# Mixing stage: the convolution added to the output projection in PSUM, and two operations given to ScalarE

**Trace summary.** The page is one execution under the profiler, slowest core; times in us unless marked ns, Lnnn a source line. Parts: engine busy times, 40 slices in busy tenths (PEclk is TensorE's granted clock), DMA queues, the critical chain, the costliest instruction groups (busy, mean ns, idle before and its releaser), DMA issues. The chain is left out here.

```text
span 3476.0 us, 48344 instructions
## 1 busy us (share of the span) xinstructions
PE 2951.9 (85%) x16831; PEld 1261.7 (36%) x16831; DVE 2375.2 (68%) x4389; ACT 1788.4 (51%) x2742; POOL 890.6 (26%) x1067
## 2 busy tenths in 40 slices
PE   6883334899999998999999859999999999999998
PEld 2331122344444444444444323333333333333333
DVE  3896432888778877777787546666666666666665
ACT  4662551355555555555555545555555555555554
POOL 0000002344444444444444112221222212222221
PEclk8997665899999999999999979999999999999999
DMA  4214763333323333333333010000000000000000
GB/s 123 93 51 146 195 194 77 59 67 64 64 60 62 62 61 61 62 59 64 62 61 58 12 34 25 25 25 25 25 25 25 25 25 25 25 25 25 25 25 13
DMA packets 81824, 194.52 MB, mean 56 GB/s; under 512 B 23568, under 2 KB 23568, under 8 KB 81456
## 3 DMA queue, kind: packets, MB, share of 16 engines
q1 hardware_dynamic: 81296, 190.00, 23.2%
q10 hardware_dynamic: 288, 1.44, 0.1%
HBM read 101.81 MB, written 80.67 MB: 52 GB/s over the span
## 5 line engine op out<-in xcount | busy, mean ns | idle before, releaser
L1269 ACT ACTIVATE a_probs<-psum 128x516 f32<-128x516 f32 (+5 forms) x1152 | 659.3, 598 | 512.5 <-PE psum L1455 496.5
L1749 ACT ACTIVATE e_gate<-psum,unscale 128x512 f32<-128x512 f32 (+2 forms) x712 | 486.2, 686 | 603.0 <-PE psum L1991 593.3
L1991 PE MATMUL psum<-e_halves,w 128*128 128x512 f16 (+2 forms) x2846 | 727.8, 382 | 18.8 <-ACT e_gate L1749 18.8
L1884 DVE SCALAR_TENSOR_TENSOR e_hidden<-psum,unscale,e_gate 128x512 f32<-128x512 f32 (+2 forms) x711 | 528.1, 745 | 260.1 <-PE psum L1991 193.3
L1339 DVE TENSOR_REDUCE a_maxima<-psum 128x1 f32<-128x512 f32 (+2 forms) x704 | 457.7, 678 | 128.6 <-PE psum L1441 80.0
L1438 PE MATMUL psum<-a_split 96*128 96x512 bf16 (+3 forms) x1536 | 485.7, 341 | 33.7 <-DVE a_maxima L1336 16.4
L1455 PE MATMUL psum<-a_split 99*128 99x258 bf16 (+5 forms) x2304 | 453.9, 279 | 32.9 <-ACT a_probs L1269 28.3
L1991 PEld LDWEIGHTS psum<-e_halves,w 128*128 128x128 f16 (+2 forms) x2846 | 287.6, 107 | 501.7 <-issue 216.9
L2001 PE MATMUL psum<-e_hidden,late 128*64 128x512 f32 (+1 forms) x1048 | 345.2, 630 | 62.9 <-DVE e_hidden L1884 62.5
L1219 POOL TENSOR_SCALAR_AFFINE_SELECT a_probs<-a_probs 128x256 f32<-128x256 f32 x512 | 204.5, 408 | 629.6 <-ACT a_probs L1269 624.9
L1336 DVE CUSTOM_DVE_ANT_0 a_allowed<-psum,a_causal 128x384 f32<-128x384 f32 (+1 forms) x512 | 303.5, 615 | 69.6 <-PE psum L1438 64.3
(11 more groups left out here) (236 smaller groups left out, 3543.0 us busy)
## 6 DMA issues: line engine op xcount, KB each, us to landing
a_split<-scratch_parts SPq DMA_DIRECT2D x192, 128.2 KB, 4.5
scratch_parts<-a_parts SPq DMA_DIRECT2D x32, 577.1 KB, 4.4
a_split<-scratch_parts SPq DMA_DIRECT2D x192, 64.1 KB, 4.7
e_x<-scratch_x SPq DMA_DIRECT2D x17, 513.0 KB, 4.4
e_h<-scratch_h SPq DMA_DIRECT2D x17, 513.0 KB, 5.2
scratch_h<-h SPq DMA_DIRECT2D x16, 513.0 KB, 4.5
scratch_mixed<-o SPq DMA_DIRECT2D x16, 513.0 KB, 4.0
n_h_in<-scratch_h SPq DMA_DIRECT2D x16, 513.0 KB, 4.5
```

The lines of the kernel that those rows point to most:

```text
L1269: act.activation(pr[(2 * at + half) % RING][0:keys, :, 0:n], psum[0:keys, b:b + 2, 0:n], ACT.Exp, scale=HD ** -0.5).then_inc(exps, 1)
L1749: act.activation(gate[y % GATE_RING][0:held, :], bank[A_BANKS[y % 2]][0:held, :], ACT.Silu, scale=chip.unscale[0:held, 0:1]).then_inc(gate ...
L1884: dve.scalar_tensor_tensor(hidden[i][0:held, :], bank[B_BANKS[y % 2]][0:held, :], chip.unscale[0:held, 1:2], gate[y % GATE_RING][0:held, : ...
L1991: ins = pe.matmul(to[0:held, :], weights[:, at:at + held], cut(halves[slot][b], c), start=part == 0, stop=part == 1)
```

**Starting point.**

| what | value |
|---|---|
| median of 3 runs | 3486.24 us (3481.92 to 3489.38) |
| the profiled execution's own time | 3478.25 us |
| its span in the profile | 3476.0 us |
| mean granted TensorE clock | 0.928 |
| TensorE busy | 2951.9 us, 85% |
| VectorE busy | 2375.2 us, 68% |
| ScalarE busy | 1788.4 us, 51% |
| GpSimd busy | 890.6 us, 26% |

**Reference program.**

```python
xr = x @ in_w.T + in_b
xp, res = jnp.split(xr, 2, axis=-1)
xc = conv1d_causal(xp, conv_w, groups=d_model)      # 4 taps, each channel by itself
xconv = xc + conv_b
dA = jnp.exp(xconv @ dt); dB = xconv @ B_w.T
dA_cp = jnp.cumprod(dA, axis=1)
yc = jnp.cumsum(dA_cp * dB, axis=1)
y = concatenate([dB[:, :1], yc[:, 1:] - yc[:, :-1] * dA[:, 1:]], axis=1) @ C_w.T
out = y * silu(res) @ out_w.T + out_b
out = out + xconv
out = (out - mean(out)) * rsqrt(var(out) + 1e-5) * gamma + beta   # over batch and tokens
```

**Patch.** TensorE accumulates two products for an output: an identity times the convolution's result, and the projection as before. ScalarE takes the sum out of PSUM and adds the bias, in VectorE's place. The first tap of the convolution, with its bias, also goes to ScalarE; VectorE keeps the other three taps and the statistics. The order of the work is not changed. The conv buffer is now given back when the output's product is done.

```diff
--- before.py
+++ after.py
@@ -347,7 +347,7 @@
         o_stored = [sem(f"o_stored{k}") for k in range(O_RING)]
         preset, posed, first = sem("preset"), sem("posed"), sem("first")
         names = """embed_ready h_ready mean_ready xc_ready sq_ready var_ready log_ready rstd_ready u_ready
-            res_ready gate_ready xp_summed xp_ready conv_steps xconv_ready dt_ready decay_ready b_ready
+            res_ready gate_ready xp_summed xp_ready first_tap conv_steps xconv_ready dt_ready decay_ready b_ready
             scan_ready bx_ready states_ready carried_ready y_ready c_ready g_ready out_ready o_ready
             stats_ready""".split()
         s = {name: sem(name) for name in names}
@@ -387,6 +387,7 @@
                         load(p + PATCH_RING)
                 elif kind == "take_out":
                     sp.wait_ge(s["o_ready"], p + 1)
+                    sp.wait_ge(first, 26)
                     sp.dma_start(bass.AP(o_dram.tensor, p * (2 * D * TP), [[TP, P], [1, TP]]), o[p % O_RING][:, :])\
                       .then_inc(o_stored[p % O_RING], 16)
             for k in range(H_RING):
@@ -436,6 +437,21 @@
                         act.wait_ge(s["xconv_ready"], x - XP_RING + 1)
                     act.activation(halves(xp[x % XP_RING][:, TAPS:]), product(("xp", x)), ACT.Identity,
                                    bias=chip.v("in_b_p")).then_inc(s["xp_ready"], 1)
+                elif kind == "conv":
+                    act.wait_ge(s["xp_ready"], x + 1)
+                    act.wait_ge(first, 14)
+                    if x >= CONV_RING:
+                        act.wait_ge(s["out_ready"], x - CONV_RING + 1)
+                    act.activation(xconv[x % CONV_RING][:, :], xp[x % XP_RING][:, 1:1 + L], ACT.Identity,
+                                   bias=chip.v("conv_b"), scale=chip.v("tap0")).then_inc(s["first_tap"], 1)
+                elif kind == "take_out":
+                    to = o[x % O_RING]
+                    act.wait_ge(s["out_ready"], x + 1)
+                    if x >= O_RING:
+                        act.wait_ge(s["stats_ready"], x - O_RING + 1)
+                        act.wait_ge(o_stored[x % O_RING], 16 * (x // O_RING))
+                    act.activation(halves(to[:, 1:T]), product(("out", x)), ACT.Identity, bias=chip.v("out_b"))\
+                       .then_inc(s["o_ready"], 1)
                 elif kind == "decay":
                     act.wait_ge(s["dt_ready"], x + 1)
                     if x >= 1:
@@ -483,12 +499,10 @@
                        .then_inc(s["u_ready"], 1)
                 elif kind == "conv":
                     to, got = xconv[x % CONV_RING], xp[x % XP_RING]
-                    dve.wait_ge(s["xp_ready"], x + 1)
-                    dve.wait_ge(first, 14)
-                    dve.tensor_scalar(to[:, :], got[:, 1:1 + L], chip.v("tap0"), chip.v("conv_b"), ALU.mult, ALU.add)\
-                       .then_inc(s["conv_steps"], 1)
+                    dve.wait_ge(s["first_tap"], x + 1)
                     for t in range(1, TAPS):
-                        dve.wait_ge(s["conv_steps"], x * (TAPS - 1) + t)
+                        if t > 1:
+                            dve.wait_ge(s["conv_steps"], x * (TAPS - 2) + t - 1)
                         dve.scalar_tensor_tensor(to[:, :], got[:, t + 1:t + 1 + L], chip.v(f"tap{t}"), to[:, :],
                                                  ALU.mult, ALU.add)\
                            .then_inc(s["conv_steps" if t < TAPS - 1 else "xconv_ready"], 1)
@@ -516,14 +530,7 @@
                     dve.tensor_tensor(halves(g), product(("c", x)), halves(g), ALU.mult).then_inc(s["g_ready"], 1)
                 elif kind == "take_out":
                     to = o[x % O_RING]
-                    dve.wait_ge(s["out_ready"], x + 1)
-                    dve.wait_ge(s["xconv_ready"], x + 1)
                     dve.wait_ge(first, 26)
-                    if x >= O_RING:
-                        dve.wait_ge(o_stored[x % O_RING], 16 * (x // O_RING))
-                    dve.scalar_tensor_tensor(halves(to[:, 1:T]), product(("out", x)), chip.v("out_b"),
-                                             halves(xconv[x % CONV_RING][:, :]), ALU.add, ALU.add)\
-                       .then_inc(s["o_ready"], 1)
                     dve.wait_ge(s["o_ready"], x + 1)
                     for c in range(3):
                         at = x * 18 + 6 * c
@@ -628,7 +635,13 @@
                 elif kind == "out":
                     pe.wait_ge(s["g_ready"], x + 1)
                     slot_free((kind, x))
-                    whole((kind, x), chip.out_w, gate[x % GATE_RING_M][:, :]).then_inc(s["out_ready"], 1)
+                    pe.wait_ge(late_loaded, 32)
+                    to = product((kind, x))
+                    for w, got, n in ((chip.const(C_IDENT), xconv[x % CONV_RING], 0),
+                                      (chip.out_w, gate[x % GATE_RING_M], 1)):
+                        for c in range(2):
+                            ins = pe.matmul(to[:, c, :], w, got[:, c * 512:(c + 1) * 512], start=n == 0, stop=n == 1)
+                    ins.then_inc(s["out_ready"], 1)
                 elif kind == "first" and x in FIRST_PRODUCTS:
                     w, got = {1: (chip.mean, chip.pos[:, 0:1]), 4: (chip.mean, f_sq), 8: (chip.in_r, f_xc),
                               10: (chip.in_p, f_xc), 15: (chip.dt_w, f_conv), 17: (chip.b_w, f_conv),
```

**Outcome.**

| | before | after |
|---|---|---|
| median of 4 executions each | 3487.16 us | 3610.20 us |
| lowest to highest | 3481.92 to 3489.38 | 3605.94 to 3622.70 |
| the profiled execution's own time | 3478.25 us | 3613.22 us |

What follows compares the result with a forecast made beforehand. VectorE was taken to set the pace in the mixing stage. Ten full-swing steps lose about 73 us, four early ones about 18, the clock 18, the last about cancel: 3486 + 109 = 3595 us, range 3558 to 3622 us.

Steps and rivals of the forecast that it cites:

- The mechanism: Mixing stage: ScalarE's first tap queues behind the variance's logarithm and exponential, and VectorE's other three taps wait; slower, chance 0.92.
- the early steps: Mixing stage, four early steps before full swing: claimed to lose about 18 us together.
- the last steps: End of the mixing stage: less work on VectorE and more on TensorE, claimed to about cancel.
- Busy time alone: Mixing stage, per pair: VectorE saves 1.27 and 0.80 us; ScalarE gets two operations of about 1.1 us, TensorE a second product.
- About 24 us from scaling to scaling: Full-swing mixing steps: about 24 us against 14.4 with scans; the others some 21, 23, 18 against 14, 15.5, 13.
- 73 us for ten steps: Mixing stage at full swing: ten steps with longer times from scaling to scaling, claimed to lose about 73 us.
- 18 us for the clock: Ten mixing steps: TensorE idles some 10 us a step, then runs matmuls slower; 1.8 us each, 18 us.
- The other side: Mixing stage: ScalarE takes first taps early, about 5 us per four-pair group gained until TensorE binds, about 3468 us; faster 0.05.

**Why the prediction was right, and where its terms were off.**

The prediction was 3595 us in a range of 3558 to 3622 us; the kernel took 3610.2 us, 123 us more than before where 109 us more were forecast. The mechanism was right; of the terms of the sum, the early steps and the last steps were set too small.

The main cause of the outcome: ScalarE's first tap stands in its queue behind the exponential of the variance of another pair, and VectorE, which until then had done its convolution beside that chain, must stop and wait for it. In the changed kernel these waits come to 153 us. VectorE's work for the next pair begins that much later, and ScalarE and TensorE wait for it in turn. With the tap alone moved ahead in ScalarE's queue, all else left as changed, the kernel took 3515.3 us beside 3505.2 us for the kernel before on the same chip: 10 us slower instead of 123. With only a wait for that exponential added to the kernel before, no work moved, it took 3606.1 us in one execution, 101 us more.

Point by point (a step is the time from one scaling of xc on VectorE to the next; four steps handle a group of four pairs):

- **Busy time alone speaks for the change, the queue's order against it.** This held. VectorE lost 31.7 us of work and the kernel lost 123 us of time. The Trainium skill, "PSUM — Partial Sum Buffer", section "Engine vs sequencer instructions", says that the queues of ScalarE, VectorE and GpSimd are strict FIFO. The trace agrees: the input of one tap had been written by 220.77 us, and the tap ran only at 244.70 us, as the exponential ahead of it in the queue was ending.
- **About 24 us from scaling to scaling in a step with scans, 21, 23 and 18 us in the other three.** Measured from pair 9 on: 25.2, 22.4, 28.0 and 19.9 us, the slower clock in it. The forecast added the clock separately (1.8 us a step); with it the third step, the first of the two with outputs, is the one that was set too short, by 3 us. Just ahead of it TensorE waited 6.2 us for VectorE's gating, which stands behind the convolution, before it came to the products that lead to the outputs; these ran in part at a lower clock (3.78 us where the same product took 1.88 us a little later) and held up the products res and xp behind them. With only the tap given to ScalarE and no identity product, the same wait was there, but the step took 24.5 us, where the forecast with the clock has 24.8. So the missing 3 us go with the two identity products of such a step, some 1.7 us each, for which the forecast had no term in these steps.
- **73 us for ten steps, and 18 us for the clock.** Together 91 us, measured 92.3 us. That the sums meet so closely is in part luck: the third step was set 3 us too short twice, and the first and second steps, six in all, up to 2.0 us too long each. The forecast also took the second step of the kernel before as 14 us, where its trace has 15.1 us. The granted clock over a group of four pairs was 0.82, against 0.97 with the tap moved ahead, and TensorE's busy time for the same products was 67.3 us against 58.4 us, so 8.8 us a group where the forecast had four times 1.8, 7.2 us. The Trainium skill, "TensorE: Matmul & The Clock Gate", section "What's actually happening", has two rates, 1.2 GHz and 2.4 GHz, the lower one after idling. The trace agrees: the eight matmul records of the products res and xp took 5.53 us after an idle time of 13.25 us, and 3.60 us where products came without a gap.
- **18 us for the early steps.** This term was mis-sized: they lost 27.4 us. In one of them 12.4 us were lost (26.4 us instead of 14.1), for there the small operations for the class token stand in the same queues: TensorE waited 9.1 us for a one-column operation of VectorE that is queued behind the convolution, and the next embedding stood behind that and took 3.76 us instead of 1.96, at a lower clock (0.68 granted in this step, 0.88 before).
- **The last steps about cancel.** Mis-sized as well: +5.4 us. In the last four outputs hardly any other work is left: an output takes 3.4 us, the time of its two products on TensorE, where it took 2.6 us of VectorE's work before, and VectorE waits 3.5 us for the first sum and 2.1 us for each of the others. With the identity product and ScalarE's take-out alone, and the tap left on VectorE, these last steps lost the same 5.4 us.
- **The other side: ScalarE early enough, VectorE never waits, and about 5 us a group gained until TensorE binds.** The order speaks against it, said the prediction, and so it was. But the price put on it, some 18 us gained, was wrong. When ScalarE was made early enough, VectorE had no more waits for the tap, and a group took 62.5 us instead of 58.2: TensorE bound already, with 58.4 us of work in those 62.5. With the identity product and ScalarE's take-out, but the tap left on VectorE, the group took the same 62.5 us. So the second half of the change loses too, and gains nothing here: by the medians 20.0 us with it alone and 10.1 us with the tap early besides, and 12.9 and 14.3 us in the mixing stage from pair 1 on.

The Trainium skill, "Perfetto Trace Analysis", section "Optimizing Scalar/DVE Operations", says that giving some operations to ScalarE may make sense where VectorE is saturated. VectorE was, with 54.9 of 58.2 us, and no run here got faster than the kernel before by it: with the tap in one place of ScalarE's queue the kernel lost 123 us, with the tap in another 10 us, both with the identity products.

**What to carry to other kernels.**

An operation that is moved to another engine takes the place that the program's order gives it there; before counting what it saves, look up in the timeline when that engine comes to that place, and compare it with the time at which the first engine used to begin. In this kernel ScalarE was early enough at the head of the next step, and too late at the old owner's turn. And count the busy time of the engine that receives work stage by stage: here relief for VectorE at 94% was worth nothing, as TensorE stood at 90% and was given more.

**What the runs showed of the hardware that was not expected.**

The first tap on ScalarE takes 1.23 us (mean 1226 ns over 16), not the 1.1 us that was estimated from the take-out of xp (1114 ns), though both are identities over 128x1024. The tap has a bias and a scale that are read from memory, where the other has a bias alone, and it reads SBUF where the other reads PSUM. Other rows of these traces point to both. The exponential of the decays, which reads PSUM and to which the program gives neither bias nor scale from memory, took 1011 ns (mean of 4, kernel before), and the square and the exponential of the same kind that read SBUF took 1057 ns (mean of 16 each). So by an estimate from these rows some 46 ns of the 112 go with SBUF and the rest, some 66 ns, with the scale. No run changed one of the two alone.
